# Key and value products around the first turn of x, a second gate bank for unit 3, and a two-step normalisation of the second group

## What was changed

- The key products run ahead of the first turn of x, and the value products right behind it (they ran ahead of unit 2's gate product). 12 idle matmuls run first where 21 did, and 5 behind the key products where 1 did. The values' operand `ctx1T` is no longer loaded: each batch's value product is done twice from `ctxT`, into two halves of the rows. The load of the values goes to SyncE's queue, that of `c2` to ScalarE's.
- Unit 3's gate product uses bank `att[1]`, so units 3 and 4 wait for an earlier silu.
- Tiles 7, 0, 1, 2 of the second group: VectorE subtracts the mean right after the statistics (`centre`), ScalarE multiplies by `rstd` (`scale_rows`); before, VectorE did both at once when `rstd` was there.
- The contexts of tiles 1 and 2 are turned after unit 11's up product, not after unit 12's gate product, and projected one step sooner. Some down products, low parts, weight casts, the turn of the routing weights and `queries()` move; the down product of unit 9 goes ahead of `turn_x(1)`.

```diff
 C2, C2_W = columns(cos=NPOS, sin=NPOS, m16=H, m4=4, m8=H2, valid=1)
-AW, AW_W = columns(ctxT=NB * S_CTX, kw=D, kws=D, bias=6, gw=E, vw=D, ctx2T=NB * R2, ctx1T=NB * P, qw=D, qws=D, ow=D)
-N_WARM, N_FILL = 21, 1
+AW, AW_W = columns(ctxT=NB * S_CTX, kw=D, kws=D, bias=6, gw=E, vw=D, ctx2T=NB * R2, qw=D, qws=D, ow=D)
+N_WARM, N_FILL = 12, 5
 AW_PARTS = [0, AW["vw"][0], AW["qw"][0], AW_W]
...
         o_ps, x1_ready = sem("o_ps"), sem("x1_ready")
-        xn_ready = sem("xn_ready")
+        xn_ready, xn_centred, xn_scaled = sem("xn_ready"), sem("xn_centred"), sem("xn_scaled")
         xT_ps, xT_hi_ready, xT_lo_ready = sem("xT_ps"), sem("xT_hi_ready"), sem("xT_lo_ready")
...
-            if m == 1:
+            if m in (1, 3):
                 return att[1]
...
             sp.dma_start(w[:, 0:1, :], wall[:, 0:1, :]).then_inc(ld_w[0], 16)
-            sp.dma_start(c2_sb[:], c2).then_inc(ld_c2, 16)
+            sp.dma_start(attw_sb[:, AW_PARTS[1]:AW_PARTS[2]], attw[:, AW_PARTS[1]:AW_PARTS[2]]).then_inc(ld_values, 16)
             for i, (a, b) in list(enumerate(W_LOADS))[1:]:
...
             act.dma_start(xr[:, 0:3, :], x[:, 0:3, :]).then_inc(ld_xa, 16)
-            act.dma_start(attw_sb[:, AW_PARTS[1]:AW_PARTS[2]], attw[:, AW_PARTS[1]:AW_PARTS[2]]).then_inc(ld_values, 16)
+            act.dma_start(c2_sb[:], c2).then_inc(ld_c2, 16)
             act.dma_start(attw_sb[:, AW_PARTS[2]:], attw[:, AW_PARTS[2]:]).then_inc(ld_queries, 16)
...
                 nc.scalar.activation(cT[:, t, 0:r], ctx_ps[t][:, TC:TC + r], ACT.Identity, bias=aw["bias"][:, 5:6]).then_inc(cT_ready, 1)
+            def scale_rows(tiles, n):
+                act.wait_ge(rstd_ready, n)
+                for i, t in enumerate(tiles):
+                    act.wait_ge(xn_centred, n + i)
+                    nc.scalar.activation(xn[:, t, :], xn[:, t, :], ACT.Copy, scale=rstd[:, t:t + 1]).then_inc(xn_scaled, 1)
...
                     route_exp(1)
+                if m == NCH - 2:
+                    ctxT_copy(1)
+                    ctxT_copy(2)
                 silu(m)
...
                     for step, n in ATTENTION.get(i, []):
-                        if step == "turn_ctx":
+                        if step == "turn_ctx" and n == 0:
                             ctxT_copy(n)
                 if m == NCH - 1:
+                    scale_rows([1, 2], 3)
                     xT_high(1)
...
                         hidden_high(n)
+                if m == EXP_UNIT + 2:
+                    scale_rows([7], 1)
+                if m == NCH - 2:
+                    scale_rows([0], 2)
                 if m == 5:
...
+            def centre(tiles, n):
+                dve.wait_ge(var_ready, n)
+                for t in tiles:
+                    nc.vector.tensor_scalar(xn[:, t, :], xr[:, t, :], mv[:, t, 0:1], None, ALU.subtract).then_inc(xn_centred, 1)
             def normalise(tiles, at):
                 n_norm[0] += 1
-                if n_norm[0] <= 2:
-                    dve.wait_ge(sd_ready, n_norm[0])
-                    then(nc.vector.reciprocal(rstd[:, at:at + len(tiles)], sd[:, at:at + len(tiles)]))
-                else:
-                    dve.wait_ge(rstd_ready, n_norm[0] - 2)
+                dve.wait_ge(sd_ready, n_norm[0])
+                then(nc.vector.reciprocal(rstd[:, at:at + len(tiles)], sd[:, at:at + len(tiles)]))
                 for i, t in enumerate(tiles):
...
                     norm_stats([0], 0)
+                    centre([0], 4)
                 if t == 2:
                     norm_stats([1, 2], 1)
+                    centre([1, 2], 5)
...
                                 norm_stats([7], 7)
+                                centre([7], 3)
                         if step == "context" and n in (2, 5, 6):
...
                             add_attention(n)
-                    for step, n in ATTENTION.get(i - 2, []):
-                        if step == "project" and n == 0:
-                            normalise([n], n)
-                if m == EXP_UNIT + 2:
-                    normalise([7], 7)
                 if m == LAST:
...
                     hidden(n)
-                if m == steps_at("project", 2) // 2:
-                    normalise([1, 2], 1)
-                if m == 0:
+                if m == 1:
                     queries()
...
                 for i, t in enumerate(GROUPS[g]):
-                    pe.wait_ge(xn_ready, 4 * g + i + 1)
+                    pe.wait_ge(xn_ready if g == 0 else xn_scaled, i + 1)
                     last = nc.tensor.transpose(att[0][:, i * P:(i + 1) * P], xn[:, t, :], ident)
...
                 elif 1 <= m <= NCH:
-                    pe.wait_ge(silu_done, m - 1 if m in (2, EXP_UNIT + 1) else m)
+                    pe.wait_ge(silu_done, m - 1 if m in (2, 3, 4, EXP_UNIT + 1) else m)
                 elif m > NCH + 1:
...
                     pe.wait_ge(combT_ready, 1)
-                    pe.wait_ge(silu_done, 2)
+                    pe.wait_ge(silu_done, 4)
                 if 7 in steps:
...
                 for b in range(NB):
-                    nc.tensor.matmul(value_ps[:, b * D:(b + 1) * D], aw["ctx1T"][:, b * P:(b + 1) * P], aw["vw"], start=True, stop=True)
+                    near_ctx = aw["ctxT"][:, b * S_CTX:b * S_CTX + KEY2]
+                    for e in range(2):
+                        nc.tensor.matmul(value_ps[KEY2 * e:KEY2 * e + KEY2, b * D:(b + 1) * D], near_ctx, aw["vw"], start=True, stop=True)
+                for b in range(NB):
                     last = nc.tensor.matmul(value_ps[0:R2, (NB + b) * D:(NB + b + 1) * D], aw["ctx2T"][:, b * R2:(b + 1) * R2],
...
             keep_warm(N_WARM)
-            pe.wait_ge(ld_c1, 16)
-            turn_x(0)
             pe.wait_ge(ld_keys, 16)
...
             keep_warm(N_FILL)
+            pe.wait_ge(ld_c1, 16)
+            turn_x(0)
+            project_values()
             pe.wait_ge(w_hi_ready, 1)
...
                 for i in (2 * m, 2 * m + 1):
-                    if i == COMB_AT[0]:
-                        project_values()
                     if i in COMB_AT:
...
                 if m == NCH - 1:
+                    down(NCH - 5)
                     turn_x(1)
-                    down(NCH - 5)
                     down(NCH - 4)
...
-HIGH_SPLIT_AT = {1: [4], 3: [5], 4: [6], 5: [7], 6: [8, 9, 10], 9: [11], 10: [12], 11: [13]}
+HIGH_SPLIT_AT = {1: [4], 3: [5], 4: [6], 5: [7], 6: [8, 9, 10], 9: [11], 10: [12, 13]}
 LOW_SPLIT_AT = {1: [4], 3: [5, 6], 4: [7], 6: [8], 7: [9], 8: [10], 9: [11], 10: [12], 11: [13]}
...
 HIGH_AT = LOW_AT | {EXP_UNIT - 1: [EXP_UNIT - 2], EXP_UNIT: []}
-LOW_AT = LOW_AT | {NCH - 1: []}
+LOW_AT = LOW_AT | {EXP_UNIT + 1: [], EXP_UNIT + 2: [EXP_UNIT - 1, EXP_UNIT], NCH - 1: []}
 HIDDEN_AT = {EXP_UNIT: [], EXP_UNIT + 1: [EXP_UNIT, EXP_UNIT + 1]}
-DOWN_AT = {EXP_UNIT + 1: [], NCH - 1: [], NCH: [], LAST - 1: [], LAST: [LAST - 5, LAST - 4, LAST - 3, LAST - 2]}
-COMB_AT = [4, 2 * NCH + 4]
+DOWN_AT = {4: [], EXP_UNIT + 1: [], NCH - 3: [], NCH - 1: [], NCH: [], LAST - 1: [], LAST: [LAST - 5, LAST - 4, LAST - 3, LAST - 2]}
+COMB_AT = [5, 2 * NCH + 4]
...
     22: [("turn_probs", 5), ("context", 4), ("project", 0)],
-    23: [("context", 5), ("context", 6)],
-    24: [("turn_ctx", 1), ("turn_ctx", 2)],
-    25: [("project", 1), ("project", 2)],
+    23: [("context", 5), ("context", 6), ("down", NCH - 7), ("turn_ctx", 1), ("turn_ctx", 2)],
+    24: [("project", 1), ("project", 2)],
+    10: [("down", 0)],
 }
...
         "ctxT": a["ctx_1024"].reshape(NB * S_CTX, D).T,
-        "ctx1T": np.repeat(a["ctx_1024"][:, None, 0:KEY2, :], 2, axis=1).reshape(NB * P, D).T,
         "ctx2T": ctx2.reshape(NB * R2, D).T,
```

## The program it belongs to

```python
# cross attention: 16 heads of 8, window of 65 keys, rotary positions
x = x + attention(layernorm(x), ctx, ctx)
# feed-forward: 8 experts of 176 hidden features, top 2 per token, and a shared one of 352
h = layernorm(x)
combine = top2(softmax(h @ gate_w.T)) * 2.5
y = sum_e combine[:, e] * ((silu(h @ w_gate[e]) * (h @ w_up[e])) @ w_down[e])
x = x + y + (silu(h @ sw_gate) * (h @ sw_up)) @ sw_down
```

## The kernel as it stood

| what | value |
|---|---|
| median of 3 runs | 97.52 us (97.42 to 98.91) |
| the profiled execution: time, span | 97.49 us, 95.7 us |
| TensorE (PE) busy | 89.4 us, 93% of the span |
| VectorE (DVE) busy | 78.4 us, 82% |
| GpSimd (POOL) busy | 56.2 us, 59% |
| ScalarE (ACT) busy | 55.3 us, 58% |
| the chain of work that ended last | PE 86%, DVE 7%, issue 2%, POOL 1% |

### One profiled run, no edit

One profiled execution on the slowest core, in us unless ns is written; L12 is line 12 of the kernel. 1 busy time (PEld: TensorE's weight loads), 2 busy tenths in 40 slices (PEclk: granted clock), 3 DMA queues, 4 the chain that ended last, 5 costly groups with the idle time before them and its releaser, 6 DMA issues.

```text
span 95.7 us, 1471 instructions
## 1 busy us (share of the span) xinstructions
PE 89.4 (93%) x443; PEld 65.0 (68%) x443; DVE 78.4 (82%) x170; ACT 55.3 (58%) x109; POOL 56.2 (59%) x55
## 2 busy tenths in 40 slices
PE   5999999999999999998999949999999999999970
PEld 1335678654665578996787738878788878887860
DVE  2078899978999993699979979999867599998980
ACT  0604997775459699970823327699425557447700
POOL 0042299537498899559997284100057999499400
PEclk9999999999999999999999999999999999999997
DMA  1699993039940000000000000000499700000003
GB/s 52 193 347 417 415 398 127 7 87 396 391 123 1 0 3 0 0 7 0 0 0 0 0 3 0 0 0 14 142 396 329 219 14 0 0 0 0 0 0 110
DMA packets 4055, 10.02 MB, mean 105 GB/s; under 512 B 576, under 2 KB 2112, under 8 KB 3792
## 3 DMA queue, kind: packets, MB, share of 16 engines
q1 hardware_dynamic: 3184, 8.83, 25.6%
q10 hardware_dynamic: 864, 1.11, 3.5%
HBM read 9.38 MB, written 0.56 MB: 104 GB/s over the span
## 4 chain that ended last, share of the span: by engine, by line
PE 86%; DVE 7%; issue 2%; POOL 1%; DVEq 0%; POOLq 0%
PE bank L867 13%; PE bank L826 13%; PE bank L828 12%; PE bank L827 12%; PE bank L1003 8%; PE bank L874 6%; PE bank L972 3%; PE bank L927 2%; PE bank L801 2%; DVE hid_lo L687 1%; DVE xn L549 1%; PE bank L922 1%; DVE probT L640 1%; PE bank L887 1%; PE bank L814 1%
## 5 line engine op out<-in xcount | busy, mean ns | idle before, releaser
L354 POOL TENSOR_TENSOR hid<-raw,spread 128x512 f32<-128x512 f32 x22 | 33.6, 1542 | 17.3 <-DMA spread<-comb_rows 10.9
L450 ACT ACTIVATE sg<-bank 128x512 f32<-128x512 f32 (+1 forms) x28 | 16.5, 598 | 20.8 <-PE bank L828 20.5
L687 DVE TENSOR_TENSOR hid_lo<-hid,hid_hi 128x512 fp32r<-128x512 f32 (+1 forms) x27 | 25.5, 948 | 0.4 <-ACT hid_hi L457 0.2
L826 PE MATMUL bank<-xT_hi,w_hi 128*128 128x512 f32 (+1 forms) x54 | 22.4, 415 | 0.2
L827 PE MATMUL bank<-xT_lo,w_hi 128*128 128x512 f32 (+1 forms) x54 | 21.3, 395 | 0.0
L828 PE MATMUL bank<-xT_hi,w_lo 128*128 128x512 f32 (+1 forms) x54 | 21.3, 395 | 0.0
L322 POOL TENSOR_TENSOR w_lo<-w,w_hi 128x384 fp32r<-128x384 f32 x14 | 14.9, 1071 | 9.3 <-ACT w_hi L407 6.5
L680 DVE TENSOR_TENSOR raw<-sg,bank 128x512 f32<-128x512 f32 x22 | 14.9, 679 | 3.7 <-PE bank L828 1.9
L457 ACT CAST hid_hi<-hid 128x512 fp32r<-128x512 f32 (+1 forms) x27 | 16.5, 615 | 0.0
L826 PEld LDWEIGHTS bank<-xT_hi,w_hi 128*128 128x128 f32 (+1 forms) x54 | 10.0, 186 | 3.6 <-issue 1.4
L828 PEld LDWEIGHTS bank<-xT_hi,w_lo 128*128 128x128 f32 (+1 forms) x54 | 10.0, 186 | 2.5
(11 more groups left out here) (146 smaller groups left out, 123.0 us busy)
## 6 DMA issues: line engine op xcount, KB each, us to landing
spread<-comb_rows SPq DMA_DIRECT2D x2, 1024.0 KB, 8.4
w<-wall SPq DMA_DIRECT2D x2, 768.0 KB, 9.9
spread<-comb_rows SPq DMA_DIRECT2D x2, 768.0 KB, 5.0
spread<-comb_rows SPq DMA_DIRECT2D x4, 256.0 KB, 3.5
w<-wall SPq DMA_DIRECT2D x1, 576.0 KB, 8.8
w<-wall SPq DMA_DIRECT2D x1, 384.0 KB, 7.4
outT<-xrT SPq DMA_DIRECT2D x3, 128.0 KB, 6.2
attw_sb<-attw ACTq DMA_DIRECT2D x1, 296.0 KB, 7.5
```

The costliest lines, as they stand in the source:

```text
L354: nc.gpsimd.tensor_tensor(hid[:, m % 4, :], raw[:, m % RAW, :], spread[:, min(c - NSH, E), :], ALU.mult).then_inc(scaled, 1)
L450: nc.scalar.activation(sg[0:wc, m % 3, :], gate_bank(m)[0:wc, :], ACT.Silu).then_inc(silu_done, 1)
L687: nc.vector.tensor_tensor(hid_lo[0:wc, m % 4, :], hid[0:wc, m % 4, :], hid_hi[0:wc, m % 4, :].bitcast(F32), ALU.subtract).then_inc(lo_done, 1)
L826: nc.tensor.matmul(dst, wh, xT_hi[:, g, :], start=True, stop=False)
```

## Expected

TensorE, busy for 93% of the span, was taken to bound the kernel. Gains of 0.55 + 0.6 + 0.9 + 0.2 = 2.25 us took 97.5 to 95.3 us, range 94.2 to 96.8.

## Measured

The kernel now needs 2.5% less time.

| | before | changed |
|---|---|---|
| first measurement, median | 97.47 us (97.42 to 98.91, 4 runs) | 95.18 us (94.71 to 96.77, 4 runs) |
| ratio | | 0.975, 95% interval 0.9703 to 0.9797 |
| second measurement, median | 97.78 us (97.47 to 99.63, 7 runs) | 94.61 us (94.45 to 95.89, 4 runs) |
| ratio | | 0.968, 95% interval 0.9648 to 0.9712 |

A forecast was written before the change was run, and what follows sets the result against it.

The forecast's parts named there:

- Value products out of the loop: Early units: four value products holding TensorE 0.88 us mid-loop move behind the first turn of x; net gain 0.55 us.
- about 0.3 us is lost because six products run longer than the four: After the first turn: six value products start the first gate product 0.5 us later, 0.3 us of it counted lost.
- Bank for unit 3 and a later down product: Units 3, 4 and unit 0's down product: two 0.25 us gaps and a 0.4 us softmax wait go; 0.6 us counted.
- The second turn: Second group's turn: TensorE's 1.22 us wait for xn goes, through contexts turned sooner and early mean subtraction; 0.9 us counted.
- perhaps 0.3: Split behind the second turn: the down product moved ahead leaves less to cover it, a loss of perhaps 0.3 us.
- The contexts: At the contexts: low parts moved out of unit 9 spare up to 0.4 us; 0.2 us counted.
- The rival: First units: shorter warm-up leaves TensorE slow, some 3 us of work taking twice as long, near 98.3 us; no separate chance.
- the discount for VectorE: Bank and down product term: VectorE nearly full from 21 to 36 us, so 0.6 of 0.9 us is counted.

## Looking back

### Why the prediction came out: the stages, and the steps that were off

The forecast was 95.3 us; 95.18 and, measured again, 94.61 us came out of 97.5 to 97.8. **The main cause of the gain is idle time and work taken out of TensorE's stream ahead of the second group's first unit: 2.90 us there, of which 2.69 remain at the end of the stream.** Of these, 1.45 us are won up to 41 us (the value products, two gaps and a wait for the softmax), 0.65 at the contexts and 0.80 at the second group's turn, as the starts of the same matmuls in undisturbed profiles show (97.49 us before, 94.77 us after).

- *Value products out of the loop, 0.55 us net.* Confirmed in size: with the idle matmuls, the key and value products and the order of loads put back alone, the units from 26 to 41 us start 0.57 us later. The step "about 0.3 us is lost because six products run longer than the four" was wrong in its reason. The first gate product did start 0.57 us later (9.88 to 10.45), but 0.39 us of it already stood at the first turn: VectorE's first addition, ahead of its statistics, waited for the output bias until 5.39 us where it had started at 5.00. Unit 1 is 0.40 us late, so the overrun of 0.18 us was made good behind it. Kernels with the old order of loads started their first unit 0.14 us later than the kernel before, so part of that delay goes with the execution and not with the change; how much is open.
- *Bank for unit 3 and a later down product, 0.9 us of which 0.6 were counted since VectorE is nearly full.* The size came out, but not for the reason given. The lead grew by 0.85 us (from 0.60 at unit 2's up product to 1.45 at unit 6). With the bank and the down product alone put back it still grew by 0.22 us (0.71 to 0.93), as unit 3's gap stayed away: the turn of the routing weights now stands between unit 2's two products, which gives silu more time (argued from the order, not tested by itself). That leaves 0.63 us for this part, of unit 4's gap and the softmax wait. VectorE took nothing back: the lead stayed at 1.45 while it was busy for 13.8 of 15 us (26 to 41 us).
- *The second turn, 0.9 us.* It brought 0.80 us (2.10 to 2.90). By the starts, the four turns take 0.35 us instead of 1.93, which is 1.58 us won; 0.52 are lost behind them, in the split, where "perhaps 0.3" stood, and 0.27 at the turn of the contexts of tiles 1 and 2, which comes sooner now and takes 0.67 us instead of 0.40.
- *The contexts, counted as 0.2 us.* This is the term that was mis-sized: 0.65 us. The mechanism was the one named, low parts moved out of unit 9. Before, TensorE waited there 0.37 us by the row, 0.54 by the starts, for VectorE, whose low part had taken 1.39 us beside GpSimd's scaling; that wait is gone. Each traced kernel in which the low parts stay moved shows 0.63 to 0.65 us between units 10 and 11. No run put this move back alone.
- *What the prediction did not see.* Behind these products the moved low part and a scaling of GpSimd become ready within 0.03 us of each other, and whoever starts second is held up by the other. With VectorE first the two low parts took 0.68 and 0.89 us, with GpSimd first 3.23 us together; both were seen in executions of the same changed kernel, and between units 11 and 12 they differ by 0.87 us. With the idle matmuls, the value products and the loads put back, GpSimd came first in the trace and the kernel took 96.0 us or more; that same kernel with one more small operation on GpSimd, so that VectorE came first, took 95.45 us.
- *What the prediction credited.* It put the gain at the turn down to contexts turned sooner and to the mean subtracted while the reciprocal deviation is made. At the turn the first of these, with the down product moved ahead, does most: with the one-step normalisation put back alone, the four turns took 0.58 us, and 1.95 with contexts and down product put back as well. The two-step normalisation earns its place at the contexts instead. Without it VectorE's normalisation of tile 7 took 1.32 us beside GpSimd's scaling, where the same operation took 0.32 us for tile 0 and the subtraction alone 0.29, and TensorE then waited 1.14 us; unit 14 came 1.25 us later than in the changed kernel, of 2.04 with the whole of that part undone. The kernel took 97.2 us in the median and 96.51 in the profiled execution, where 0.72 us of the loss lies in the second group, behind a later load of the routing weights. ScalarE, which now does the scaling, took 0.40 us for a tile alongside GpSimd.
- *The rival (a shorter warm-up leaves TensorE slow, 98.3 us)* did not come: the granted clock is full from 0 to 17 us in the undisturbed profiles of both kernels, the higher of its two levels, 2.4 GHz.

The Trainium skill, "SBUF — State Buffer", section "Who interferes with whom", states that VectorE and GpSimd share one pair of ports, that the operation issued first holds it to its end, and that the other blocks entirely; it names VectorE operations with two inputs in SBUF and `tensor_scalar` in its fast modes. The traces agree: the low part (two inputs in SBUF) took 0.68 us or up to 1.8, the one-step normalisation of a tile 0.32 or 1.32, while products with one input in PSUM stayed at 0.65 to 0.69 us next to GpSimd.

The parts do not add up. Undone one at a time they make unit 14 start 1.44, 0.52 and 2.04 us later, together 4.00, where the whole lead is 2.90. By the ratios it is 1.5, 1.2 and 2.3 us, together 5.0, where all of them brought 3.1 (0.032 of 97.8 us) in the second measurement; against the first, which gave 2.5%, each of them would be 0.7 us smaller. Undoing a part moves the operations of VectorE and GpSimd against each other, and the order of one meeting alone is shown to be worth 0.87 us in the traces of one kernel, and 0.55 us in the time of another.

So the time came out close in part by luck. The turn and the value products were sized well, but the contexts were 0.45 us short, the discount for VectorE stood in for a gap that another move closed, and the order of a meeting that was not foreseen decides over 0.87 us.

### What to carry to other kernels

Read a gain from the starts of the same matmuls in both traces, stage by stage: what is left after each stage shows where it was won and where it was given back. Where an operation takes far longer in one place than its like elsewhere (here 0.32 and 1.32 us), look at what the engine beside it was doing, and move the operation to a time when that one is idle or hand it to another engine (here ScalarE, 0.40 us a tile). A part that costs more when undone than it can explain points at such a meeting; a small delay on one side is a cheap test of it.

### What the runs showed of the hardware that was not expected

- An operation more can be time less: in the kernel with the idle matmuls, the value products and the loads put back, one more operation on GpSimd (128x32 elements, recorded at 0.71 us, most of it beside VectorE's low part) took the ratio from 0.9833 to 0.9777.
- The order at such a meeting can differ between executions of one kernel: in one both are recorded from 43.73 us and VectorE gets through first, in another GpSimd starts first by 0.02 us (43.58 and 43.60). Another meeting, in the second group, held the low part for 1.69 us and TensorE for 0.99 us in the profiled execution of the kernel with the idle matmuls, the value products and the loads put back (97.73 us), after the load of the routing weights had come late.
- In one execution the granted clock fell to half, 0.56 on average from 50.0 to 53.6 us, after two short waits of TensorE (0.17 and 0.27 us). The kernel with the idle matmuls, the value products and the loads put back had waits of 0.16 and 0.27 us at the same products and kept its full clock, so these waits alone do not explain it; the cause is open.
